# Two fused graph layers: a new order of the layer 0 steps, and a new split of the work between the layers

## The diff under test

In each step TensorE now makes the next step's scores, the last step's mix, and then this step's own sums (before, the sums of the last step, at a place that a table chose). VectorE's `scale` stands between the two clips of a step. The masks of the first tiles of layer 1 are made in step 12. Behind the loop, blocks 2 and 3 get their residual through TensorE (an identity product into the same bank) and have their eight partial products folded by GpSimd, block 1's affine step and normalisation go to GpSimd, and the layer 1 queries of block 0 go to ScalarE, in two pieces. Keys come in three pieces. The second half of the first scores uses banks 4 to 7, and the scores of the next pair stand ahead of the values.

```diff
-            for s in range(STEPS + 1):
-                if s and s not in SCORES_FIRST:
-                    sums(s - 1)
+            for s in range(STEPS):
                 if s + 1 < STEPS:
                     score0(s + 1)
...
-                if s in SCORES_FIRST:
-                    sums(s - 1)
...
+                if s:
+                    mix0(s - 1)
+                sums(s)
                 if s == 14:
-                    pe.wait_ge(l0_logged, s)
                     fill("O0.1")
                     project_out0(1)
-                if s:
-                    mix0(s - 1)
...
+            pe.wait_ge(l0_logged, STEPS - 1)
+            fill("T1.0")
+            turn_x1(0)
+            mix0(STEPS - 1)
             fill("O0.2")
-            pe.wait_ge(l0_clipped, 2 * STEPS)
-            project_out0(2)
+            project_last_out0(2)
+            fill("O0.3")
+            project_last_out0(3)
             pe.wait_ge(c_loaded, DMA)
             taken_from("T1.0")
             fill("K1.0")
             project1("K1.0")
-            fill("O0.3")
-            project_out0(3)
             fill("Q1.0")
             project1("Q1.0")
-            half_scores()
             fill("T1.1")
             turn_x1(1)
-            fill("V1.0")
-            project1("V1.0")
+            pe.wait_ge(l0_logged, STEPS)
             fill("T1.2")
             turn_x1(2)
+            half_scores()
+            taken_from("T1.2")
+            pe.wait_ge(l0_scaled, STEPS)
+            fill("K1.1")
+            project1("K1.1")
+            fill("Q1.1")
+            project1("Q1.1")
             fill("T1.3")
             turn_x1(3)
             taken_from("T1.3")
-            fill("K1.1")
-            project1("K1.1")
+            fill("K1.2")
+            project1("K1.2")
             other_half_scores()
+            score1(2)
+            turn(0)
+            fill("V1.0")
+            project1("V1.0")
+            turn(1)
             fill("V1.1")
             project1("V1.1")
-            turn(0)
-            score1(2)
-            turn(1)
             turn(2)
             turn(3)
...
+            def project_last_out0(part):
+
+                target = bank_of(f"O0.{part}")[:, 0:P]
+                pe.wait_ge(l0_clipped, 2 * STEPS)
+                pe.wait_ge(inputs_biased, 4)
+                pe.matmul(target, ident[:, :], x_bo[:, BLOCKS[part][0], :], start=True, stop=False)
+                if part == 2:
+                    pe.wait_ge(l0_folded, 3)
+                    mm = pe.matmul(target, context[2][:, 0:P], w_t["O0"], start=False, stop=True)
+                else:
+                    pe.wait_ge(l0_folded, 5)
+                    pe.matmul(target, scaled[:, (STEPS - 2) % SCALED, 0:P], w_t["O0"], start=False, stop=False)
+                    pe.wait_ge(l0_scaled, STEPS)
+                    for k in range(4):
+                        mm = pe.matmul(target, scaled[:, (STEPS - 1) % SCALED, k * P:(k + 1) * P], w_t["O0"],
+                                       start=False, stop=(k == 3))
+                mm.then_inc(filled, 1)
...
# VectorE
                     if s == 11:
                         add_residual0(0)
-                    if s == 15:
-                        add_residual0(1)
+                    if s >= 2:
+                        scale(s - 2)
                     clip(2 * s + 1)
...
-                if s >= 2:
+                else:
                     scale(s - 2)
...
+                if s == 12:
+                    make_bias_masks(0, 2)
...
                 if s == 15:
+                    add_residual0(1)
                     first_stats(1)
-                if s == 16:
-                    affine(1)
-                    second_stats(1)
-            add_residual0(2)
-            first_stats(2)
-            normalise0(1)
-            add_residual0(3)
-            first_stats(3)
+            last_stats(2)
+            off_mean(2)
+            last_stats(3)
             affine(2)
-            take_queries1("Q1.0")
+            off_mean(3)
+            second_stats(1)
+            second_stats(2)
             affine(3)
-            second_stats(2)
             second_stats(3)
-            make_bias_masks(0, 2)
             normalise0(2)
...
# ScalarE, behind the second exponential of a step
                 if s:
                     inverse_sums(s - 1)
...
+            log_sums(STEPS - 1)
+            inverse_sums(STEPS - 1)
+            take_turned_x1(0)
             deviation(4)
             deviation(6)
...
# GpSimd
+            pool.wait_ge(l0_added, added_by(13))
+            fold(context[2], 2 * P, 2)
+            fold(context[2], P, 3)
+            pool.wait_ge(l0_scaled, STEPS - 1)
+            fold(scaled[:, (STEPS - 2) % SCALED, :], 2 * P, 4)
+            fold(scaled[:, (STEPS - 2) % SCALED, :], P, 5)
+            affine(1)
+            normalise0(1)
```

More of the change, by code:

```diff
@@ L108, in turn_slots @@
         if p == 4:
-            slots.append(("Q1", "act"))
+            slots.append(("Q1.2", "act"))
         for g, (_, end) in enumerate(GROUPS):
@@ L246, in sum_bank @@
         def sum_bank(s):
-            return 4 if s == STEPS - 1 else 6
+            return 7 if s == STEPS - 1 else 6
         def mix_bank(s):
-            return {STEPS - 2: 5, STEPS - 1: 0}.get(s, 7)
+            return {STEPS - 2: 5, STEPS - 1: 4}.get(s, 7)
         def scaled_of(s):
@@ L259, in build @@
         adj_loaded = sem("adj_loaded")
-        q1_moved = [sem("q1_moved0"), sem("q1_moved1")]
+        q1_moved = [sem(f"q1_moved{i}") for i in range(3)]
         stored = sem("stored")
@@ L285, in build @@
         out_made = [sem(f"out_made{g}") for g in range(len(GROUPS))]
-        NORM_ORDER = [0, 1, 2, 3, 4, 6, 5, 7] + [2 * PARTS + g for g in range(len(GROUPS))]
+        NORM_ORDER = [0, 1, 2, 4, 6, 3, 5, 7] + [2 * PARTS + g for g in range(len(GROUPS))]
         def norm_tiles(n):
@@ L310, in _, with move_queries @@
             sp.dma_start(x_tok[:, :, :], x_view).then_inc(x_loaded, DMA)
[L312 to L322, removed]
+            def move_queries(part, t0, t1):
+                cols = slice(t0 * P, t1 * P)
+                sp.dma_start(q1[1][0:2 * HD, cols], q1[0][2 * HD:P, cols]).then_inc(q1_moved[part], DMA)
+                sp.dma_start(q1[1][2 * HD:P, cols], q1[0][0:2 * HD, cols]).then_inc(q1_moved[part], DMA)
+            sp.wait_ge(taken["act"], taken_by("Q1.0"))
+            move_queries(0, 0, 1)
+            sp.wait_ge(taken["act"], taken_by("Q1.1"))
+            move_queries(1, 1, 4)
+            sp.wait_ge(copied["act"], copied_by("Q1.2"))
+            move_queries(2, 4, T)
             for g, (t0, t1) in enumerate(GROUPS):
@@ L363, in project1 @@
                 bank_free(name)
+                if name == "V1.0":
+                    pe.wait_ge(l1_masked, 2)
                 if which == "V":
@@ L368, in project1 @@
                 else:
-                    weights = w_t["Q1"] if which == "Q" else w_t["K1m" if t0 else "K1"]
+                    weights = w_t["Q1"] if which == "Q" else w_t["K1m" if t0 >= 4 else "K1"]
                     mm = pe.matmul(bank_of(name)[:, 0:(t1 - t0) * P], weights, x1_t[:, t0 * P:t1 * P], start=True, stop=True)
@@ L377, in turn_x1 @@
                 for t in range(t0, t1):
-                    pe.wait_ge(x1_made[part], t - t0 + 1 if part else 1)
+                    pe.wait_ge(x1_made[part], t - t0 + 1)
                     mm = pe.transpose(bank_of(name)[:, (t - t0) * P:(t - t0 + 1) * P], x_tok[:, t, :], ident[:, :])
@@ L385, in project_out0 @@
                 t0, t1 = tiles(part)
-                w = (t1 - t0) * P
                 for t in range(t1 - t0):
[L388 to L392, removed]
-                    else:
[L394 to L408, removed]
@@ new lines, in project_out0 @@
+                    if part == 0:
+                        pe.wait_ge(l0_added, added_by(FIRST[1] - 1))
+                    else:
+                        pe.wait_ge(l0_folded, 1)
+                        pe.wait_ge(l0_clipped, 2 * STEPS - 2)
+                    mm = pe.matmul(bank_of(name)[:, t * P:(t + 1) * P], context[part][:, t * P:(t + 1) * P], w_t["O0"],
+                                   start=True, stop=True)
+                mm.then_inc(filled, 1)
[14 more added lines that the diff above has]
+                                       start=False, stop=(k == 3))
@@ L451, in mix0 @@
                     pe.wait_ge(l0_scaled, s)
+                elif s == STEPS - 2:
+                    pe.wait_ge(l0_clipped, 2 * s + 2)
                 else:
-                    pe.wait_ge(l0_clipped, 2 * s + 2 if s == STEPS - 2 else 2 * s + 1)
+                    taken_from("O0.1")
                 if s == 4:
@@ L487, in other_half_scores @@
                     rows = slice(HD * r, HD * (r + 1))
-                    mm = pe.matmul(bank(r), q1[1][rows, 0:P], k1[rows, HALF:N], start=True, stop=True)
+                    mm = pe.matmul(bank(4 + r), q1[1][rows, 0:P], k1[rows, HALF:N], start=True, stop=True)
```

(144 more changed lines are left out.)

55 lines of the change are left out of this document (14 added, 41 removed), and 7 rows, old and new, of the table FILLS.

## The computation

```python
# per batch element; 4 heads of 32; adj (1024 x 1024) is shared
def layer0(x):
    q, k, v = x @ Wq.T + bq, x @ Wk.T + bk, x @ Wv.T + bv
    s = clip(q @ k.T / sqrt(32), -10, 10)
    s = where(adj == 0, -10, s)
    out = (softmax(s) @ v) @ Wo.T + bo + x
    return layernorm(out) * gamma + beta
def layer1(x):
    q, k, v = x @ wq.T + bq, x @ wk.T + bk, x @ wv.T + bv
    s = where(adj == 0, -inf, q @ k.T / sqrt(32))
    return (softmax(s) @ v) @ wo.T + bo
x = layernorm(x + layer0(x))
x = layernorm(x + layer1(x))
```

## Where the time went without the edit

| | us |
|---|---|
| time, median of 3 (lowest, highest) | 166.95 (165.88, 167.90) |
| the profiled execution's own time | 167.71 |
| its span, slowest core (core 1) | 165.8 |
| its other cores | 161.7 to 163.8 |
| busy PE, DVE, ACT, POOL | 145.9, 131.7, 117.0, 41.8 |

### Its profile

How to read it: one execution, slowest core, us unless ns; L and a number is a source line. 1 busy time by engine, 2 the same in 40 slices (tenths; PEclk the granted TensorE clock), 3 DMA queues, 4 the chain that set the end, 5 groups by cost and what they waited for, 6 DMA issues and landing times. The chain is left out here.

```text
span 165.8 us, 4186 instructions; the slowest of 8 cores (161.7 to 165.8 us)
## 1 busy us (share of the span) xinstructions
PE 145.9 (88%) x1664; PEld 83.3 (50%) x1664; DVE 131.7 (79%) x256; ACT 117.0 (71%) x206; POOL 41.8 (25%) x50
## 2 busy tenths in 40 slices
PE   7769988998989879898659998999999999999890
PEld 2242213213236246565326665676776776776760
DVE  1377388797979999967876799888989798979643
ACT  3225796959698697984224787988969986998522
POOL 7600011568263599250030000100002100210020
PEclk9975899999999999999985899999999999999998
DMA  4999990099920000000200000030000100010002
GB/s 133 246 142 133 240 167 3 1 147 135 188 42 4 0 4 0 4 4 0 63 0 2 0 0 4 0 67 0 0 6 2 36 0 6 0 36 0 0 5 62
DMA packets 8163, 7.80 MB, mean 47 GB/s; under 512 B 2384, under 2 KB 6224, under 8 KB 8144
## 3 DMA queue, kind: packets, MB, share of 16 engines
q0 software_dynamic: 4976, 3.93, 18.1%
q1 hardware_dynamic: 3168, 3.61, 7.9%
HBM read 10.42 MB, written 0.52 MB: 66 GB/s over the span
## 5 line engine op out<-in xcount | busy, mean ns | idle before, releaser
L720 DVE SCALAR_TENSOR_TENSOR stage<-psum,clip_mask 128x1024 f32<-128x1024 f32 x32 | 37.8, 1213 | 5.0 <-PE psum L429 5.0
L1003 ACT ACTIVATE stage<-stage,row_max 128x1024 f32<-128x1024 f32 x32 | 36.5, 1148 | 5.1 <-DVE row_max L797 3.0
L807 DVE CUSTOM_DVE_ANT_0 stage<-psum,bias_mask 128x1024 f32<-128x1024 f32 x28 | 33.2, 1221 | 6.0 <-issue 4.4
L972 ACT ACTIVATE ring<-stage 128x1024 f32<-128x1024 f32 x32 | 33.5, 1051 | 5.3 <-DVE stage L720 4.9
L520 PEld LDWEIGHTS psum<-ident,stage 128*128 128x128 f32 x256 | 28.1, 143 | 13.2 <-ACT stage L1003 7.5
L520 PE MATMUL psum<-ident,stage 128*128 128x128 f32 x256 | 33.4, 283 | 0.8 <-DVE ring L819 0.6
L1013 ACT ACTIVATE ring<-psum 128x512 f32<-128x512 f32 x34 | 18.3, 595 | 9.5 <-PE psum L520 9.5
L1119 POOL TENSOR_TENSOR context_sum<-context_sum,scaled 128x512 f32<-128x512 f32 x11 | 14.1, 1281 | 36.3 <-DVE scaled L729 36.2
L429 PE MATMUL psum<-q,k 32*128 32x128 f32 (+2 forms) x256 | 19.3, 417 | 3.0 <-DVE stage L720 2.7
L819 DVE COPY ring<-psum 128x512 f32<-128x512 f32 x30 | 19.6, 684 | 1.8 <-PE psum L520 1.8
L443 PE MATMUL psum<-ring,ones 128*32 128x512 f32 x128 | 17.1, 605 | 3.0 <-ACT ring L972 3.0
(11 more groups left out here) (98 smaller groups left out, 155.3 us busy)
## 6 DMA issues: line engine op xcount, KB each, us to landing
bias_mask<-adj POOLq DMA_DIRECT2D x1, 2048.0 KB, 17.7
clip_mask<-adj_t POOLq DMA_DIRECT2D x5, 256.0 KB, 12.8
c_in<-pack_c SPq DMA_DIRECT2D x1, 640.0 KB, 8.5
adj_int<-adj_t SPq DMA_DIRECT2D x1, 512.0 KB, 6.4
clip_mask<-adj_t POOLq DMA_DIRECT2D x1, 512.0 KB, 14.5
x_tok<-x SPq DMA_DIRECT2D x1, 512.0 KB, 11.8
q_moved<-q SPq DMA_DIRECT2D x4, 128.0 KB, 2.3
b_in<-pack_b SPq DMA_DIRECT2D x1, 448.0 KB, 7.3
```

The lines of the kernel that those rows point to most:

```text
L720: dve.scalar_tensor_tensor(out=stage[:, u % STAGE, :].rearrange("p (h n) -> p h n", h=2), in0=pair_banks(u), scalar=0.5, in1=mask_of(s)[:, ...
L807: dve.tensor_tensor_reduce(out=stage[:, u % STAGE, :], in0=psum[:, 2 * (u % 2):2 * (u % 2) + 2, :].rearrange("p b n -> p (b n)"), in1=bias ...
L972: act.activation(ring[:, u % (2 * RING), :], stage[:, u % STAGE, :], ACT.Exp, scale=EXP_SCALE0).then_inc(l0_exped, 1)
L1003: act.activation(stage[:, u % STAGE, :], stage[:, u % STAGE, :], ACT.Exp, bias=row_max[:, u:u + 1], scale=-1.0, accum_out=row_sum[:, u:u + ...
```

## Forecast, written ahead of the run

VectorE was taken to bound the layer 0 loop nearly alone. Loop even, first layer 1 scores at about 85 instead of 88.37, next pair even: 3.4 us off 166.95, so 163.6 us, range 160.8 to 167.2.

## Measured

New time over old: 1.034, so slower.

| | before | after |
|---|---|---|
| median us (lowest, highest) | 166.51 (165.88, 167.90) | 172.61 (171.40, 172.75) |
| ratio, 95% interval | | 1.034 (1.025 to 1.042) |
| span of the slowest core; median of the cores | 165.8; 162.4 | 170.9; 167.7 |

The changed kernel is 3.4% slower.

What follows compares the result with a forecast made beforehand.

Steps and rivals of the forecast that it cites:

- I count the loop as even, 1.5 us either way: Layer 0 loop: most of 3.9 us score waits removed, against 3 to 4 us inverse waits and 0.6 us mask work.
- The rival: Loop: inverse wait in nearly every step, +9 us against 3.5 gained, about 172 us; slower by over 1%: chance 0.10.
- the wait for the inverse: Loop: scaling waits for ScalarE's inverse, 0.6 us in perhaps six of sixteen steps, so 3 to 4 us.
- the first half of the chain: Behind the last clip: last scaling ends about 1 us earlier, last tile normalised at about 79.5 to 80 instead of 83.46.
- the queue of late key and query products eats about 1 us: Behind the last normalised tile: queue takes about 1 us of its lead, scores come at about 85 instead of 88.37.
- The pair of scores behind them no longer waits: Layer 1, behind the first scores: the next pair's wait goes, but V1.0, 0.7 us, moves into the busy stretch.
- even: Layer 1 start: the next pair's vanished wait and the moved V1.0, 0.7 us, cancel, so no net change.

## Afterwards

### Why the prediction was wrong

**The forecast was 3.4 us faster, and the kernel is 3.4% slower (172.61 us against 166.51).** The main cause is GpSimd's affine step on block 0 of layer 0, which the change also rewrote, in lines that the diff above leaves out. Before, it was four whole-block operations of 128x512, two of them ahead of the deviation that ScalarE delivers, and 2.4 us of work stood behind it. Now all of it stands behind, 6.6 us, and its first part is one operation per tile of 128x128, four in 3.9 us. VectorE waits 2.8 us for the block in step 13, TensorE idles 3.05 us behind it, and its granted clock then falls to 0.50 of full speed (1.2 of 2.4 GHz). The kernel before with only GpSimd's block 0 rewritten in this way took 170.75 us, a ratio of 1.028 (1.022 to 1.034), against 1.034 for the whole change. By the rows, over half of the added 4.2 us is work that moved behind the deviation, and about 1 us is the per-tile form; which of the two would do alone was not tried. The Trainium skill (TensorE: Matmul & The Clock Gate, "Part 1: The HAM clock gate") gives 1.2 GHz for an array that has been idle and 2.4 GHz for a busy one; the trace agrees, with scores of 2.09 us behind the idle stretch and 1.17 us otherwise.

**"I count the loop as even, 1.5 us either way": this step failed, through a term that was not in it.** First to last clip took 62.7 us against 58.4 on core 0. What the sum did hold came out well. Up to the end of step 12's clips the changed kernel was only 0.3 us behind (48.0 against 47.7 us from the first clip), so up to there the new order of scores, mix, own sums and scaling neither gains nor loses. Over the loop VectorE's waits for scores fell from 4.9 to 1.8 us, and the waits of its scalings, for the mix, the inverse and their handover, rose from 2.0 to 4.8 us; the forecast had 3 to 4 more for these. The masks that moved in took 0.7 us (forecast: 0.6). Behind step 12 the last scaling of the loop waited 1.0 us, and 2.8 us are the missing term, GpSimd: the prediction spoke of what leaves VectorE, and did not ask when GpSimd would now deliver what VectorE waits for next.

**The rival came near in the number only.** The prediction's other side had the wait for the inverse cost 0.6 us in nearly every step, 9 us in all, and about 172 us. The time is 172.6 us, but all waits of the scalings grew by 2.8 us, so that agreement is chance.

**A second cost was hidden behind the first.** With only GpSimd's block 0 put back in whole-block operations, the changed kernel still took 170.5 us. The mask operations of step 12 then met GpSimd's and took 1.27 and 1.76 us in place of 0.41 and 0.69. With the moved masks put behind the loop as well, first to last clip fell from 61.7 to 60.0 us; the time, 169.9 us, does not show that gain clear of the noise. The Trainium skill (SBUF — State Buffer, "Who interferes with whom") says that VectorE in its 2-port modes, which operations like these masks can enter, and GpSimd contend for a shared pair of ports, and that the later one is blocked for the whole operation of the first. By that rule a mask that starts at 57.95 beside a GpSimd operation of 57.83 to 59.17 waits until 59.17; it ended at 59.71, 0.54 us later, a little less than its own 0.69, so the trace agrees roughly. Which mode the masks ran in no trace shows.

**Behind the loop, the first half of the chain came as forecast, and the second did not.** The last scaling ended 0.9 us earlier from the last clip (forecast: 1). The last tile was normalised 2.6 us earlier on core 0 (forecast: 3.5 to 4), and 3.5 us earlier once GpSimd's block 0 was back in its old form. The step that failed is "the queue of late key and query products eats about 1 us". From that tile to the other half of the scores it took 4.0 us before and 8.6 us after, on core 0. About 1.8 us of the 4.6 are the longer queue itself: it took 5.7 us at full clock in the changed kernel with GpSimd's old form, the masks behind the loop and the first half scores ahead of the transpositions of blocks 1 and 2. The rest is mainly the clock: TensorE stood 3.3 us in front of transpositions that wait for GpSimd's block 1, with the first half scores behind them in its queue, and then did the 1.14 us of scores in 2.09 and the 1.56 us of key and query products in 2.93 (on core 5). With the first half scores alone put ahead, the first maxima came 3.1 us and the other half 1.6 us earlier. The sum was also off by itself: a tile 3.5 to 4 us earlier, less 1 us, is 2.5 to 3 us and puts the scores at 85.4 to 85.9 us, not at 85.

**"The pair of scores behind them no longer waits": false.** The queries go in smaller pieces, so that pair's come late, and TensorE waits for their copy by DMA: 2.04 us on the slowest core of the changed kernel, whose clock fell once more behind it, but 0.58 us on core 0. There the stage from the other half to the third full-row maximum of layer 1 took 10.5 us against 10.3, so "even" held on that core, for another reason than the one given. On the slowest cores it took 13.1 us against 11.3.

**What is shown, and what is open.** With GpSimd's block 0 in its old form, the masks behind the loop and the first half scores ahead, the ratio to the kernel before is 1.001 (0.995 to 1.008), but it counts four of ten executions; all ten have a median of 168.84 us against 166.30, and the typical core (the median of the eight) is 1.2 us longer. So these three are most of the loss, and some 1% is left. Their shares do not add up, since one hides another: the old GpSimd form alone took 2.3 us off the typical core, all three 4.1 us of some 5.4. The kept trace has 1.6 us of the rest in the loop, where the clip mask of step 12 takes 1.27 us beside GpSimd (0.66 before) and the scaling of step 15 waits 0.99 us. There the other half of the scores comes 1.8 us earlier than before, and the lead is gone by the third maximum, behind a wait of 2.23 us for moved queries; what that wait costs by itself was not tried.

### What to carry to other kernels

When a change touches a helper engine's code, price its path from its last input to what the main engine waits for next, also where the change looks like a rewriting in place. Work that is done ahead of the last input is free here, and a form that merges it with what comes behind that input is not. An idle time of TensorE can cost a second time through the clock, as the stretches of 3.05 and 3.3 us did here, so put work that is ready ahead of work that waits for another engine. Where the slowest core sets the time, look at the typical core as well. Before moving a fast bf16 operation of VectorE to a new place, look at what GpSimd does there.

### What the runs showed of the hardware

- GpSimd's operation with two per-partition scalars (subtract and multiply in one) took 0.78 us for 128x128 (3.12 us for four); its subtraction or product with a broadcast column took 1.04 us for 128x512, four times the data. Four small ones beside VectorE's masks took 3.89 us.
- VectorE's mask of 128x2048 in bf16 took 0.69 us beside GpSimd's small operations and 1.76 us beside a 128x512 addition; that of 128x1024 took 0.41 us, and 1.27 us beside a 128x512 product.
- Behind an idle stretch of 3.05 us TensorE was granted 0.50 of its clock from 66 to 69 us and 0.58 from 69 to 72 us, and 32 score matmuls took 2.09 us in place of 1.17. Half clock also followed an idle stretch of 1.72 us, behind one of 0.75, in the changed kernel with GpSimd's old form, while one of 1.68 us in the kernel before left the clock at 1.00.
- In five of eight kept traces, that of the kernel before among them, one or two of the eight cores had a granted clock of 0.50 from 12 to 15 us, and first to last clip was 2.8 to 2.9 us longer on them.
